# Bucket pass of a graph network: a new order of TensorE's three stages, and fp32 column numbers in a compare

**Profiler page.** How to read it: one execution, slowest core, us unless ns; L and a number is a source line. 1 busy time by engine, 2 the same in 40 slices (tenths; PEclk the granted TensorE clock), 3 DMA queues, 4 the chain that set the end, 5 groups by cost and what they waited for, 6 DMA issues and landing times.

```text
span 10620.5 us, 99188 instructions
## 1 busy us (share of the span) xinstructions
PE 6468.3 (61%) x22770; PEld 4406.6 (41%) x22771; DVE 4393.9 (41%) x7869; ACT 3006.0 (28%) x4649; POOL 5852.2 (55%) x5556
## 2 busy tenths in 40 slices
PE   0288888881477877771444444444666666666665
PEld 0144444441244444441322222224666666666665
DVE  3555555553344444444544444443222222222324
ACT  0144444441244444441222222222222222222221
POOL 6777777775777777775677777773111111111111
PEclk9988888885688888885566666665555555555555
DMA  8344444442233333331222222221000000000000
GB/s 306 101 129 130 132 128 132 128 132 95 79 102 103 101 103 103 103 97 27 60 63 63 63 63 63 63 62 30 21 21 20 21 21 21 20 22 20 21 20 22
DMA packets 561624, 798.10 MB, mean 75 GB/s; under 512 B 162586, under 2 KB 306858, under 8 KB 553354
## 3 DMA queue, kind: packets, MB, share of 16 engines
q1 hardware_dynamic: 371912, 482.15, 15.0%
q0 software_dynamic: 172640, 195.75, 8.7%
q10 hardware_dynamic: 16994, 119.45, 2.7%
HBM read 497.93 MB, written 298.87 MB: 75 GB/s over the span
## 4 chain that ended last, share of the span: by engine, by line
PE 20%; POOL 19%; issue 6%; ACT 5%; DVE 1%; DMA 0%; POOLq 0%; DVEq 0%; ACTq 0%; SPq 0%
POOL rows_by_src_bucket L693 14%; PE ps_two L859 8%; PE ps_gv L842 5%; POOL arena L718 4%; PE ps_out L868 4%; PE ps_pos L868 4%; ACT arena L1003 2%; ACT arena L1004 2%; DMA rows_by_src_bucket<-arena,put_idx 0%; POOLq L619 0%; DVE arena L1340 0%; DVE arena L1343 0%; DVE arena L1348 0%; ACT arena L980 0%; DVE H L1180 0%
## 5 line engine op out<-in xcount | busy, mean ns | idle before, releaser
L693 POOL DMA_INDIRECT rows_by_src_bucket<-arena,put_idx x1568 | 1606.2, 1024 | 494.0 <-issue 440.8
L625 POOL DMA_INDIRECT G<-h_rows,src_idx x1568 | 1532.6, 977 | 477.9 <-issue 477.9
L625 POOL DMA_INDIRECT G<-in_x,src_idx x1470 | 1546.7, 1052 | 448.0 <-issue 441.3
L842 PE MATMUL ps_gv<-ident,arena 128*128 128x128 f32 x1984 | 486.9, 427 | 1125.7 <-ACT arena L1004 1124.3
L754 PE MATMUL ps_gv<-arena,w_src 128*128 128x512 f32 x1568 | 1001.2, 774 | 0.0
L751 PE MATMUL ps_gv<-attr,w_attr 65*128 65x512 f32 x1568 | 983.8, 761 | 0.0
L816 PE MATMUL ps_pos<-arena 128*128 128x392 f32 x390 | 325.9, 939 | 1048.1 <-DVE arena L1193 1048.1
L859 PE MATMUL ps_two<-arena 128*128 x3968 | 872.7, 410 | 85.1 <-issue 85.1
L859 PEld LDWEIGHTS ps_two<-arena 128*128 128x128 f32 x3968 | 865.7, 330 | 109.5 <-issue 109.5
L842 PEld LDWEIGHTS ps_gv<-ident,arena 128*128 128x128 f32 x1984 | 388.6, 223 | 1172.1 <-ACT arena L1004 637.1
L1231 DVE TENSOR_SCALAR arena<-ps_gv 128x512 f32<-128x512 f32 x392 | 267.0, 681 | 1257.9 <-PE ps_gv L757 1257.5
(11 more groups left out here) (224 smaller groups left out, 11308.4 us busy)
## 6 DMA issues: line engine op xcount, KB each, us to landing
inj<-first_edge_rows SPq DMA_DIRECT2D x588, 256.0 KB, 3.2
running_sums<-arena SPq DMA_DIRECT2D x392, 256.0 KB, 2.4
same<-same_dst SPq DMA_DIRECT2D x1176, 64.0 KB
rows_by_src_bucket<-zeros ACTq DMA_DIRECT2D x62, 1072.0 KB
first_edge_rows<-zeros ACTq DMA_DIRECT2D x56, 896.0 KB, 5.6
attr<-in_attr_t SPq DMA_DIRECT2D x392, 128.0 KB, 3.5
G<-h_rows,src_idx POOLq DMA_INDIRECT x1568
rows_by_src_bucket<-arena,put_idx POOLq DMA_INDIRECT x1568
```

The costliest lines, as they stand in the source:

```text
L625: pool.indirect_dma_start(out_, None, table_in, bass.IndirectOffsetOnAxis(ap=index, axis=0)).then_inc(s, 16)
L693: pool.indirect_dma_start(bucket_d, bass.IndirectOffsetOnAxis(ap=put_idx[:, buf, k:k + 1], axis=0), put[:, buf, k], None).then_inc(s_added ...
L842: mm = pe.transpose(turned_ps[:, buf % 2, k], onehot[:, buf % NB, k], ident[:])
```

**Timings so far.**

| what | value |
|---|---|
| median of three runs | 10625.85 us |
| the profiled execution's own time | 10622.02 us |
| its span | 10620.5 us |
| busy over the span: PE, DVE, ACT, POOL | 61%, 41%, 28%, 55% |
| bucket pass, 7500 to 10600 us: PE busy | 1990.05 of 3100 us |
| the same stretch: granted TensorE clock | 0.51 of full |
| placing pass, 5100 to 7200 us: POOL busy | 1598.19 of 2100 us |
| bucket pass, one unit: 16 picking matmuls (L859) | 3.52 us |
| bucket pass, one unit: 16 summing matmuls (L868) | 3.62 us |
| bucket pass, one unit: two ACT passes over the marks (L1003, L1004) | 1.06 us each |

**Task.**

```python
row, col = (edge_index[0], edge_index[1])          # src, dst
Wh = h @ W + b
Wr = Wh[row]
Wc = Wh[col]
dot = jnp.sum(Wr * Wc, axis=-1)
nr = jnp.sqrt(jnp.sum(Wr * Wr, axis=-1))
nc = jnp.sqrt(jnp.sum(Wc * Wc, axis=-1))
sim = dot / jnp.maximum(nr * nc, EPS)
...
prop_pos = jax.ops.segment_sum((base * sim_pos)[:, None] * Wc, row, num_segments=n_nodes)
prop_neg = jax.ops.segment_sum((base * sim_neg)[:, None] * Wc, row, num_segments=n_nodes)
...
return scale * (coeff[0] * prop_pos + coeff[1] * prop_neg + coeff[2] * Wh)
```

**Patch.** TensorE's step of the bucket pass lists its stages in another order: for step u it first picks unit u, then sums unit u - 1, then turns the marks of unit u + 2. The lags stay as they were, and so do the waits and the buffers. Apart from that, the compare that makes `hot` reads the column numbers from the fp32 tile `lane` and no longer from a bf16 copy of it; the bucket numbers and the result stay bf16, and the copy is gone.

```diff
-        lane_b = sb("lane_b", [P, P], BF16)
...
-            pipeline(pe, (turn_marks, -2), (pick, 0), (sum_unit, 1), n=NU, trips=UTRIPS)
+            pipeline(pe, (pick, 0), (sum_unit, 1), (turn_marks, -2), n=NU, trips=UTRIPS)
...
-            then(v.tensor_copy(lane_b[:], lane_i))
...
-                v.tensor_tensor(hot[:, buf % 2].rearrange("p (k t) -> p k t", t=NT), across(lane_b[:, 0:NT], SLOTS),
+                v.tensor_tensor(hot[:, buf % 2].rearrange("p (k t) -> p k t", t=NT), across(lane[:, 0:NT], SLOTS),
                                 along(bucket[:, at], NT), ALU.is_equal).then_inc(s_hot, 1)
```

**Predicted.** The bucket pass was taken as bound by a loop through GpSimd, ScalarE and TensorE; removing 4.33 us for each of 248 units, 1074 us, and a little more, about 1085 us, gave 9540 us, range 9310 to 9620 us.

**Outcome.** Faster: a run takes 13.2% less time than it did.

The median after the change is 9221.26 us (9217.18 to 9232.88), against 10624.85 us for the kernel before on the same chip: 0.8683 of the time, 95% interval 0.8668 to 0.8698. The profiled execution has a span of 9215.6 us. The gain is 1404 us where 1085 us were forecast, and the time lies 89 us under the low end of the range.

What follows compares the result with a forecast made beforehand.

Steps and rivals of the forecast that it cites:

- The main cause: Bucket pass: a loop through three engines idles TensorE 4.33 us before each turn; the new order removes it, about 1085 us.
- The step that failed: TensorE's clock in the bucket pass: granted clock stays at 0.50, the 1.2 GHz level, so no gain is counted.
- a tail: Bucket pass: a faster TensorE clock once it runs without a gap, counted as none, left to the range down to 9310 us.
- the waits other than the turn's had slack: TensorE's bucket pass: pick needs marks turned a step earlier, sum needs weights from a pick a step earlier; no wait expected.
- The compare was rightly priced at nothing: VectorE's compare, 965 ns for 784 elements: bf16 buys no speed, fp32 should cost none; little counted of 110 us in gathers.
- The forecast's slow case: ScalarE keeps the loop serial; fp32 compare of twice 965 ns delays GpSimd 392 times, 380 us: 11000 us; slower had 0.02.

**Why the forecast had the direction and missed the size.**

**The main cause was read rightly.** The kernel before lost 4.3 us to 4.5 us in nearly every one of 248 units (of 1024 bucket rows), while TensorE stood before the turn of a unit's one-hot marks until GpSimd and ScalarE had made them. With pick and sum ahead of the turn, the wait is gone: 1125.7 us before the turns became 55.6 us, all of it one wait at the start of the pass. The new order alone, with the bf16 column numbers kept, took 9214.86 us, and the whole change 9221.26 us, against 10625 us. With only the pick ahead of the turn, 0.97 us of waiting a unit stayed and the kernel took 9698 us. So the wait goes by as much work as stands ahead of the turn.

**The step that failed is the clock.** The forecast counted no gain from a faster TensorE, because at the end of the pass of the kernel before the engine ran without a gap at a granted clock of 0.50; the range left 230 us below 9540 us as a tail for it. That stretch was the drain after the last turns, a few units long, and it stood in for a pass of 248 units. In the pass after the change TensorE ran from 8014.63 us on without a wait at 1.2 GHz, and after some two and a half units it was granted 2.4 GHz: 16 picks went from 3.5 us to 1.90 us. The pass averages 0.67 of full where it had 0.51.

Why the drain stayed at half is not shown. Its windows in the kernel before, and TensorE's timeline of the same kernel shortly ahead of it:

```profile
10533.00:10544.00 11.00, 10.86 (x52) 10.86 (x52) 3.67 (x12) 2.10 (x4) 0.00 (x0) 0.50 0.01 1
10544.00:10555.00 11.00, 11.00 (x53) 11.00 (x53) 6.37 (x21) 0.42 (x2) 0.00 (x0) 0.50 0.00 0
```

```profile
10494.89 1.97 PE L842 MATMUL ps_gv<-ident,arena 128*128 128x128 f32 x8 [4.32 <-ACT arena L1004]
10496.65 2.77 PE L859 MATMUL ps_two<-arena 128*128 x16
10499.26 1.95 PE L868 MATMUL ps_out<-arena 128*128 128x64 f32 x16
```

TensorE was busy for 21.86 of 22 us there and the clock did not rise, while it had risen during a pick soon after a wait of 4.32 us, so that 16 summing matmuls took 1.95 us. So in this kernel running without a gap did not by itself bring the clock up, and a wait in every unit did not always keep it down. That its clock rose at all was on record before the change, and the forecast did not use it.

**The size of the terms.** The kernel with the turn between pick and sum took 9698 us at a granted clock of 0.51; less its waits of 0.97 us a unit, it would take about 9457 us, which lies inside the range. By that estimate the new order at half clock is worth some 1168 us and the risen clock some 236 us net of the waits that come with it: together the 1404 us measured. The wait had been put at 1085 us and was sized well, since 1125.7 us less the 55.6 us that stayed are 1070 us. The idle time of 85.1 us before the picks, in which TensorE loads its bucket addresses, was left out of the sum; 2.1 us of it were left with the turn between pick and sum, and 28.1 us after the change.

**Why the clock did not stay up.** At full clock TensorE reaches the sum before VectorE has added the sum two units back, and waits 2.73 us; some 2 us after that wait it is at half again. The forecast held that the waits other than the turn's had slack, and did not name this one; it comes to 168.2 us. VectorE is late because a small operation on tiles in SBUF takes 1.91 us in place of 0.17 us while GpSimd subtracts, and because it loads addresses for 1.03 us. With GpSimd's subtraction moved to ScalarE the product took 168 ns on the mean in place of 598 ns, the wait shrank to between 0.98 and 1.31 us, and the kernel took 8972 us. The Trainium skill, "SBUF — State Buffer", section "SBUF: two separate sides", says that a VectorE operation with two SBUF inputs and a GpSimd operation that reads SBUF exclude each other for a whole instruction; the 1.91 us beside GpSimd's 1.92 us agree. The Trainium skill, "TensorE: Matmul & The Clock Gate", section "HAM oscillation — how this bites in real kernels", describes a loop whose waits throw the clock back in every round; the 30.5 us cycle of four units here agrees, with a wait of 2.73 us where the loop described there waits 3 to 5 us for DMA.

**What stays open.** I held that the clock falls only after waits. In four kernels (the change, picks issued twice, marks made by ScalarE, and the last with turns and picks issued twice) all 200 falls from 7400 us to TensorE's last matmul came during a wait of 0.67 us or more or within 2.6 us of its end. A fall after a fixed time at full clock does not fit: the stretches at full lasted 10 us in nearly every cycle of the change, and 24 to 55 us in the last of the four. But waits of about 1 us were often followed by no fall, and no run had a pass without waits: the one that was to have none kept waits of 1.1 us to 1.7 us for address loads once in four units, at a clock of 0.91. That waits go with falls is shown; that they are the only cause is not.

**The compare was rightly priced at nothing.** It takes 965 ns with either type, and fp32 column numbers alone gave 10616.7 us, 0.9998 of the time before (0.9989 to 1.0008). The forecast's slow case, a compare of twice the length and a loop that stays serial, had neither half.

**What to carry to other kernels.**

Where a loop passes through three engines, put as much of the waiting engine's other work as the round trip takes between the stage that frees a buffer and the stage that needs it refilled; in this kernel 3.4 us ahead of the turn left 0.97 us of the wait, and 7 us left none. When a change closes TensorE's gaps, price both levels of its clock, and look for the engine that becomes the last at the faster level, since the falls of the clock here followed the waits for it. The drain at the end of the loop was a poor sample here of what the steady loop would be granted.

**What the runs showed of the hardware.**

More TensorE work cost less than its own duration: 248 extra picks of 16 matmuls, 1.8 us each at full clock, lengthened the kernel by 212 us and not by 446 us or more. They filled 119 us of waits, and the granted clock went from 0.67 to 0.77. And this compare with broadcast operands on VectorE had no speed to lose: 784 elements took 965 ns with bf16 and with fp32 column numbers.
